# Condition load, fillers, weight comparison and batch 7's scaling moved between engines and places in a fused FFN kernel

**Profile.** The page is one execution under the profiler, slowest core; times in us unless marked ns, Lnnn a source line. Parts: engine busy times, 40 slices in busy tenths (PEclk is TensorE's granted clock), DMA queues, the critical chain, the costliest instruction groups (busy, mean ns, idle before and its releaser), DMA issues.

```text
span 177.9 us, 1712 instructions
## 1 busy us (share of the span) xinstructions
PE 171.1 (96%) x563; PEld 119.2 (67%) x563; DVE 116.8 (66%) x133; ACT 60.7 (34%) x155; POOL 23.9 (13%) x24
## 2 busy tenths in 40 slices
PE   6899999999959999999999999999999999999994
PEld 2669997777625458768775666667765655768883
DVE  1657799999799988784449988436174532533433
ACT  2140464993501357797200998701100000000000
POOL 3000019329920640000000000000000000000000
PEclk9969999999999999999999999999999999999999
DMA  5999999999980199995492111112573013122334
GB/s 162 288 222 223 224 225 214 215 281 280 227 160 0 16 309 294 223 315 204 136 370 83 59 59 59 63 64 112 167 303 120 0 63 118 41 79 96 142 138 157
DMA packets 30984, 28.96 MB, mean 163 GB/s; under 512 B 1520, under 2 KB 22272, under 8 KB 30976
## 3 DMA queue, kind: packets, MB, share of 16 engines
q1 hardware_dynamic: 30304, 28.58, 61.3%
q10 hardware_dynamic: 608, 0.28, 0.8%
q0 software_dynamic: 64, 0.00, 0.0%
HBM read 20.47 MB, written 8.39 MB: 162 GB/s over the span
## 4 chain that ended last, share of the span: by engine, by line
PE 82%; SPq 6%; DVE 4%; DMA 4%; issue 2%; ACT 1%
PE out_ps L677 32%; PE hid_ps L714 8%; PE hid_ps L630 6%; PE hid_ps L615 6%; PE hid_ps L643 6%; PE hid_ps L663 6%; PE hid_ps L651 6%; PE hid_ps L608 6%; PE hid_ps L670 6%; DMA x_in<-in_x 4%; DVE xT L351 2%; SPq L189 2%; DVE x_sum L383 1%; SPq L203 1%; SPq L205 1%
## 5 line engine op out<-in xcount | busy, mean ns | idle before, releaser
L677 PE MATMUL out_ps<-wT_lo,hid 128*128 128x512 f32 (+1 forms) x128 | 57.1, 447 | 0.0
L677 PE MATMUL out_ps<-wT_hi,hid 128*128 128x512 f32 (+1 forms) x128 | 49.5, 388 | 0.0
L296 ACT ACTIVATE xT<-xT,coef,q_scale 128x256 f32<-128x256 f32 x64 | 33.2, 590 | 8.6 <-DVE coef L385 8.2
L467 DVE SCALAR_TENSOR_TENSOR x_res<-out_ps,x_res 128x512 f32<-128x512 f32 x31 | 21.2, 685 | 18.4 <-PE out_ps L677 18.4
L351 DVE STREAM_TRANSPOSE xT<-x_in 128x1024 f32<-128x1024 f32 x15 | 30.6, 2048 | 3.9 <-DMA x_in<-in_x 3.9
L677 PEld LDWEIGHTS out_ps<-wT_hi,hid 128*128 128x128 f32 x128 | 24.1, 188 | 8.9 <-issue 4.5
L677 PEld LDWEIGHTS out_ps<-wT_lo,hid 128*128 128x128 f32 x128 | 24.1, 188 | 7.8 <-issue 2.4
L307 ACT ACTIVATE junk<-xT,q_emb 128x256 bf16<-128x256 f32 x40 | 19.8, 496 | 18.3 <-DVE xT L351 18.3
L714 PE MATMUL hid_ps<-xT,w_sb 128*128 128x512 f32 x32 | 14.1, 600 | 0.2 <-ACT xT L296 0.2
L630 PE MATMUL hid_ps<-t_sum,s_mix 128*128 128x512 f32 x24 | 11.3, 595 | 2.0 <-issue 2.0
L714 PEld LDWEIGHTS hid_ps<-xT,w_sb 128*128 128x128 f32 x32 | 9.8, 309 | 4.1 <-ACT xT L296 0.5
(11 more groups left out here) (66 smaller groups left out, 174.8 us busy)
## 6 DMA issues: line engine op xcount, KB each, us to landing
x_res<-in_x SPq DMA_DIRECT2D x4, 2048.0 KB, 9.6
out<-x_res SPq DMA_DIRECT2D x31, 256.0 KB, 2.0
x_in<-in_x SPq DMA_DIRECT2D x28, 256.0 KB, 7.1
w_sb<-in_L_cond_W SPq DMA_DIRECT2D x4, 256.0 KB, 6.6
x_res<-in_L_ffn_weight SPq DMA_DIRECT2D x4, 256.0 KB, 6.6
x_res<-in_L_ffn_rram_variation SPq DMA_DIRECT2D x4, 256.0 KB, 6.8
w_sb<-in_L_cond_W SPq DMA_DIRECT2D x1, 512.0 KB, 4.2
x_in<-in_x SPq DMA_DIRECT2D x4, 128.0 KB, 5.6
```

What stands on the lines that cost most here:

```text
L296: nc.scalar.activation(part, part, ACT.Identity, bias=coef[:, n, k:k + 1], scale=q_scale[:, n, k:k + 1]).then_inc(s_xs, 1)
L467: nc.vector.scalar_tensor_tensor(x_res[:, g % 2, c], out_ps[i % 4][:], SC_X, x_res[:, g % 2, c], ALU.mult, ALU.add).then_inc(s_out, 1)
L677: mm = nc.tensor.matmul(bank[:, cols], hid[:, g % 2, k, c * P:(c + 1) * P], w[:, k, cols], start=(k == 0 and w is wT_lo), stop=(k == KD - ...
```

**Old kernel.**

| | before |
|---|---|
| median of 3 runs | 179.79 us (179.71 to 180.47) |
| profiled execution: its time, its span | 179.71 us, 177.9 us |
| TensorE matmul busy | 171.1 us (96%), 563 instructions |
| VectorE busy | 116.8 us (66%) |
| ScalarE busy | 60.7 us (34%) |
| GpSimd busy | 23.9 us (13%) |
| chain that ended last | TensorE 82% of the span, SyncE's queue 6%, VectorE 4%, DMA 4% |
| idle of TensorE ahead of batches 2 and 3 (line 714) | 0.2 us, ended by ScalarE's scaling |
| cores' granted TensorE clock, mean | 0.99 |

**Reference program.**

```python
# x: (16, 256, 512), cond: (16, 256), W3: (256, 512), W2, weight, rram: (512, 512)
q_emb = relu(cond @ W3 + b3)
v_sum = sum(x, axis=1, keepdims=True)
h     = relu((256 * x + v_sum) * q_emb[:, None, :] @ W2 + b2)
h_q   = where(h > 0.33, 0.5, 0)          # ternary; h is never negative
w_q   = where(weight > 0.2, 0.6, where(weight < -0.2, -0.6, 0))
out   = x + einsum('bsd,od->bso', h_q, w_q + rram)
```

**Change tried.** The condition is loaded into both halves of its tile of 32 rows, from two queues, as their first transfer, and the memset of the tile is dropped. The fillers go from 10 and 5 to 8 and 4. The sum of the first half of batch 0 moves from VectorE to ScalarE, in four pieces. ScalarE sums batch 5 in place of batch 6, VectorE the other way round. The weight is loaded ahead of pair 3 and compared behind the transpose of batch 4. VectorE scales batch 7, in four pieces, and the token sums follow it at once, ahead of quantize(1, 2) and (1, 3). The product of batches 2 and 3 runs its first two feature chunks over all four outputs, starting each when its piece is scaled. Some operations of the stage behind, and of the projection of group 0, change places.

```diff
@@ -49,7 +49,7 @@
     TOK = 2 * N
     PAIRS = B // 2
     SLOTS = 3
-    WARM, WARM_2 = 10, 5
+    WARM, WARM_2 = 8, 4
     TH_X, SC_X = 0.33, 0.5
     TH_W, SC_W = 0.2, 0.6
 
@@ -70,7 +70,7 @@
     LAST = GROUPS - 1
     TILES = 8
 
-    VECTOR_SUMS = (0, 1, 2, 3, 5, 7)
+    VECTOR_SUMS = (0, 1, 2, 3, 6, 7)
     SCALAR_SUMS = tuple(n for n in range(B) if n not in VECTOR_SUMS)
 
     ctx = ExitStack()
@@ -129,7 +129,6 @@
         s_x_in = [sem(f"x_in_loaded{p}") for p in range(PAIRS)]
         s_x_res = [sem(f"x_res_loaded{g}") for g in range(GROUPS)]
         s_stored = [sem(f"stored{g}") for g in range(GROUPS)]
-        s_cond_zero = sem("cond_zeroed")
         s_cond = sem("cond_loaded")
         s_b2 = sem("b2_loaded")
         s_b3 = sem("b3_loaded")
@@ -142,12 +141,14 @@
         s_q_ps = sem("q_product_ready")
         s_q = sem("q_ready")
         s_q_scale = sem("q_scaled")
-        s_part = sem("first_batch_part_done")
+        s_part = sem("first_batch_part_transposed")
+        s_part_sum = sem("first_batch_part_summed")
         s_tr = sem("batch_transposed")
         s_sum = sem("batch_summed")
         s_coef = sem("coef_ready")
         s_acc = sem("coef_summed")
         s_xs = sem("batch_piece_scaled")
+        s_xs_last = sem("batch7_piece_scaled")
         s_th = sem("threshold_ready")
         s_mix_done = sem("weight_sum_ready")
         s_tsum = sem("token_sum_ready")
@@ -196,6 +197,7 @@
                     sp.wait_ge(s_out, g * TILES + c + 1)
                     sp.dma_start(out_tiles[g * TILES + c], x_res[:, g % 2, c]).then_inc(s_stored[g], DMA)
 
+            sp.dma_start(cond_in[0:B], cond).then_inc(s_cond, DMA)
             sp.dma_start(w3_sb[:], w3_chunks).then_inc(s_w3, DMA)
             load_first(sp, 0, (0, 2))
             load_first(sp, 1, (0, 2))
@@ -206,10 +208,10 @@
                              x_split[0, q, :, NB:2 * NB]).then_inc(s_x_in[0], DMA)
             load_pair(1)
             load_pair(2)
+            for q in range(QUADS):
+                sp.dma_start(w_in[q * BLK:(q + 1) * BLK], weight_split[q]).then_inc(s_w, DMA)
             sp.wait_ge(s_tr, 1)
             load_pair(3)
-            for q in range(QUADS):
-                sp.dma_start(w_in[q * BLK:(q + 1) * BLK], weight_split[q]).then_inc(s_w, DMA)
             for q in range(QUADS):
                 sp.dma_start(r_in[q * BLK:(q + 1) * BLK], rram_split[q]).then_inc(s_r, DMA)
             load_res(0)
@@ -278,13 +280,18 @@
 
         @block.scalar
         def _(act):
-            act.wait_ge(s_cond_zero, 1)
-            act.dma_start(cond_in[0:B], cond).then_inc(s_cond, DMA)
+
+            act.dma_start(cond_in[B:BLK], cond).then_inc(s_cond, DMA)
             load_first(act, 0, (1, 3))
             load_first(act, 1, (1, 3))
             act.wait_ge(s_warm, 1)
             nc.scalar.activation(act_warm[:], warm[0:1, 0:1], ACT.Relu)
 
+            act.wait_ge(s_part, 1)
+            for k in range(KD):
+                part = slice(0, HALF * BLK)
+                nc.scalar.activation(junk[:, k, part], xT[:, 0, k, part], ACT.Identity,
+                                     accum_out=x_part[:, k:k + 1]).then_inc(s_part_sum, 1)
             act.wait_ge(s_q, 2)
             nc.scalar.mul(q_scale[:], q_emb[:], float(N)).then_inc(s_q_scale, 1)
             act.wait_ge(s_q_scale, 1)
@@ -319,10 +326,9 @@
             for n in range(4):
                 scale_summed(n)
             sum_and_scale(4)
-            scale_summed(5)
-            sum_and_scale(6)
+            sum_and_scale(5)
+            scale_summed(6)
             copy_p1(1, 0)
-            scale_summed(7)
             copy_p1(1, 1)
             for h, cols in enumerate(COLS):
                 act.wait_ge(s_wT, h + 1)
@@ -353,7 +359,6 @@
                     x_in[:, p % SLOTS, b * NB:(b + 1) * NB].rearrange("p n (r j) -> p n j r", r=BLK)).then_inc(s_tr, 1)
 
             def prepare_first():
-                parts = (x_part[:], x_sum[:])
                 for h in range(2):
                     cols = slice(h * HALF * BLK, (h + 1) * HALF * BLK)
                     dve.wait_ge(s_x_first[h], DMA * QUADS)
@@ -361,16 +366,17 @@
                         xT[:, 0, :, cols].rearrange("p j (n t) -> p n j t", t=BLK),
                         x_in[:, 0, h * HALF:(h + 1) * HALF].rearrange("p n (r j) -> p n j r", r=BLK)
                     ).then_inc(s_part, 1)
-                    dve.wait_ge(s_part, 2 * h + 1)
-                    nc.vector.tensor_reduce(parts[h], xT[:, 0, :, cols], AX.X, ALU.add).then_inc(s_part, 1)
-                dve.wait_ge(s_part, 4)
-                nc.vector.tensor_tensor(x_sum[:], x_part[:], x_sum[:], ALU.add).then_inc(s_sum, 1)
+                dve.wait_ge(s_part, 2)
+                nc.vector.tensor_reduce(x_sum[:], xT[:, 0, :, cols], AX.X, ALU.add).then_inc(s_part, 1)
                 dve.wait_ge(s_q_ps, 1)
                 dve.wait_ge(s_b3, DMA)
                 nc.vector.tensor_tensor(q_emb[:], q_ps.rearrange("p m b -> p b m"),
                                         b3_col[:].unsqueeze(1).broadcast_to([P, B, KD]), ALU.add).then_inc(s_q, 1)
                 dve.wait_ge(s_q, 1)
                 nc.vector.tensor_scalar(q_emb[:], q_emb[:], 0.0, None, ALU.max).then_inc(s_q, 1)
+                dve.wait_ge(s_part, 3)
+                dve.wait_ge(s_part_sum, KD)
+                nc.vector.tensor_tensor(x_sum[:], x_part[:], x_sum[:], ALU.add).then_inc(s_sum, 1)
                 dve.wait_ge(s_sum, 1)
                 dve.wait_ge(s_q, 2)
                 nc.vector.tensor_tensor(coef[:, 0], x_sum[:], q_emb[:, 0], ALU.mult).then_inc(s_coef, 1)
@@ -391,7 +397,8 @@
 
             def token_sums_12(g):
                 s = g % 2
-                dve.wait_ge(s_xs, KD * (4 * g + 4))
+                dve.wait_ge(s_xs, KD * (7 if g == 1 else 4 * g + 3))
+                dve.wait_ge(s_xs_last, KD)
                 if g > 1:
                     dve.wait_ge(s_p[5], 2 * (g - 1))
                 nc.vector.tensor_tensor(t_sum[:, 0], xT[:, s, 0:2, TOK:], xT[:, s, 0:2, 0:TOK],
@@ -473,9 +480,8 @@
                 nc.vector.transpose(wT[:, :, COLS[h]].rearrange("p j (n t) -> p n j t", t=BLK),
                                     w_in[:, rows].rearrange("p n (r j) -> p n j r", r=BLK)).then_inc(s_wT, 1)
 
-            nc.vector.memset(cond_in[:], 0.0).then_inc(s_cond_zero, 1)
             nc.vector.memset(warm[:], 0.0).then_inc(s_warm, 1)
-            dve.wait_ge(s_cond, DMA)
+            dve.wait_ge(s_cond, 2 * DMA)
             for q in range(QUADS):
                 nc.vector.transpose(condT[q * BLK:(q + 1) * BLK],
                                     cond_in[:, q * CQ:(q + 1) * CQ].rearrange("p (r j) -> p j r", j=KC)
@@ -491,25 +497,30 @@
             quantize(0, 2)
             quantize(0, 3)
             transpose_batch(4)
-            prepare(5)
-            quantize(1, 0)
-            transpose_batch(6)
             dve.wait_ge(s_w, QUADS * DMA)
             nc.vector.tensor_scalar(w_gt, w_in, TH_W, SC_W, ALU.is_gt, ALU.mult).then_inc(s_wq, 1)
             dve.wait_ge(s_wq, 1)
             nc.vector.tensor_scalar(w_in, w_in, -TH_W, SC_W, ALU.is_lt, ALU.mult).then_inc(s_wq, 1)
+            transpose_batch(5)
+            prepare(6)
+            quantize(1, 0)
             quantize(1, 1)
             prepare(7)
+            dve.wait_ge(s_coef, len(VECTOR_SUMS))
+            for k in range(KD):
+                part = xT[:, 1, k, TOK + N:]
+                nc.vector.tensor_scalar(part, part, q_scale[:, 7, k:k + 1], coef[:, 7, k:k + 1],
+                                        ALU.mult, ALU.add).then_inc(s_xs_last, 1)
+
+            token_sums_12(1)
             quantize(1, 2)
             quantize(1, 3)
-
-            dve.wait_ge(s_th, 1)
-            token_sums_12(1)
-            c11(1, 0)
-            c11(1, 1)
             token_sum_3(1)
             sum_16(1, 0)
+            dve.wait_ge(s_th, 1)
+            c11(1, 0)
             token_sum_4(1)
+            c11(1, 1)
             transpose_weight(0)
             sum_167(1, 0)
             c22(1, 0)
@@ -521,18 +532,17 @@
             sum_167(1, 1)
             c22(1, 1)
             finish(0, 0)
+            c21(1, 1)
             transpose_batch(9)
             finish(0, 1)
             finish(0, 2)
-            c21(1, 1)
             transpose_batch(10)
             finish(0, 3)
+            c12(1, 1)
             finish(0, 4)
             transpose_batch(11)
-            finish(0, 5)
-            c12(1, 1)
-            finish(0, 6)
-            finish(0, 7)
+            for c in range(5, TILES):
+                finish(0, c)
 
             for g in (2, 3):
                 token_sums_12(g)
@@ -597,7 +607,7 @@
 
             def p1(g, j):
                 u = 2 * (g - 1) + j
-                pe.wait_ge(s_xs, KD * (4 * g + 2))
+                pe.wait_ge(s_xs, KD * (6 if g == 1 else 4 * g + 1))
                 if g == 1:
                     pe.wait_ge(s_cls_hid, KD + j + 1)
                 elif j == 0:
```

(26 more changed lines are left out.)

**Predicted.** TensorE was taken to set the end, with about 2.4 us of stops before the first store and no gap behind the first projection. 0.25 + 0.2 + 2.02 - 0.3 gave about 2.2 us, so 177.6 us, range 176.7 to 179.1.

**Effect.** The kernel needs nearly the same time, 0.43% less.

| | before | after |
|---|---|---|
| median of 22 runs | 179.45 us (178.52 to 180.47) | 178.59 us (177.51 to 180.08) |
| ratio, 95% interval | | 0.9957 (0.9936 to 0.9978) |
| profiled execution: its time, its span | 179.71 us, 177.9 us | 178.19 us, 176.4 us |
| VectorE busy | 116.8 us | 115.3 us |
| GpSimd busy | 23.9 us | 24.8 us |

The kernel gained 0.86 us by the medians, and the profiled executions lie 1.52 us apart. The pair of traces thus shows more than the change is worth.

What follows compares the result with a forecast made beforehand.

Steps and rivals of the forecast that it cites:

- TensorE's stop for the two token sums: Ahead of line 630: TensorE's 2.02 us idle goes, as both token sums take about 2.4 us together, ending near 47.
- the slower comparison: Weight's comparison slowed by GpSimd's mixing beside it: VectorE runs 1 us late and about half the gain is lost.
- TensorE as the path up to about 48.6 us: Before p6: the quantize ends near 47.7 us, before TensorE is free at about 48.6.
- the 0.2 us saved on TensorE ahead of the product of batches 2 and 3: Ahead of line 714: batches 2 and 3 no longer wait for the last scaled piece, so 0.2 us idle goes.
- The start, 0.25 us: Up to batch 1: q product up to 1 us earlier, but batch 1 begins when scaled, at 19.85 us; 0.25 us gained.
- 0.3 us given back at the first projection: First projection: low weights come only about 1.3 us forward, so TensorE waits there about 0.3 us.
- Fewer fillers and a clock left at 0.50: Batch 0's product: clock stays at 0.50, its 7.6 us double, time about 184 us; the strongest way to a slower kernel.

**Why the prediction had the side right and the size wrong.**

Forecast was 2.2 us of gain, to 177.6 us; measured were 0.86 us, 178.59 us, inside the range of 176.7 to 179.1. The main cause of the outcome: what the stage behind batch 1 loses is time in which VectorE and GpSimd wait for each other, and by the medians the change took away only about half of it. With GpSimd's operations between 25 and 50 us cut to 4 columns of 128, the kernel before fell from 179.45 to 177.57 us, by 1.9, and the changed kernel from 178.59 to 177.8, by 0.8. The difference of those losses is 1.1 us. With the cut in both, the ratios to the kernel before were 0.9902 and 0.9911, with intervals of 0.3% to each side: nothing of the change's worth can be measured then, though a gain of up to some 0.6 us is not excluded.

- **TensorE's stop for the two token sums, 2.02 us ahead of the first product that needs them (p6), would go: the term that was mis-sized.** The sums did shorten: the first fell from 2.26 to 1.23 us, as GpSimd was done before it. But the 2.02 us were one execution's. In two others with the old order of work behind batch 1 (the kernel before with 8 and 4 fillers, and with the changed start) the first sum took 1.29 and 1.30 us, the second 2.17, and TensorE stopped for 1.07 us. And the stop did not go: it was 0.58 us in the profiled execution of the changed kernel, 1.53 with its fillers back and 1.54 with the old start. The length of a sum depends on when VectorE arrives within a GpSimd operation of 1.25 us.
- **The same waits turned up elsewhere.** The two halves of the comparison now run while GpSimd mixes W2's blocks: 1.24 and 1.77 us in the profiled execution, about 1.76 each in two others, against 1.20 and 1.23 before. Batch 6's coefficient took 0.42, 1.07 and 1.17 us in three executions, against 0.16 alone. That is 0.8 to 2.1 us put back on VectorE's program; set against that, batch 7's coefficient, 1.14 us before, took 0.33 or 0.16. The prediction named the slower comparison as the way in which half the gain would be lost, with 1 us, but put it at nothing in its sum; the coefficient it did not name. With GpSimd's operations cut the token sums started at 44.59 us, where the forecast had them (44.5); with them, at 45.85.
- **TensorE as the path up to about 48.6 us: missed.** It was free at 48.6 us, as forecast, but the quantize (the comparison with the threshold) that had been moved behind the token sums ended near 49.0 and not 47.7, and p6 started at 49.15. VectorE worked without a stop from the last quantize of batches 0 and 1 to that point, so the 0.2 us saved on TensorE ahead of the product of batches 2 and 3 did not lie on the path there. That is read off the chain of this one execution.
- **The start, 0.25 us because batch 1 begins when it is scaled: the reason failed, the size may hold.** Batch 1 was scaled at 19.40 us and its product started at 20.32, behind batch 0's product, so the start and length of batch 0's product do count. With the changed start alone the kernel took 178.79 us, ratio 0.9971 (0.9947 to 0.9995): about 0.5 us less, with an interval of 0.1 to 1 us that holds the 0.25.
- **0.3 us given back at the first projection: too small.** From the first p6 to group 2's first product the old order took 32.0 to 32.1 us in four executions, the new one 32.5, 32.5 and 32.9. So 0.4 to 0.9 us went. In the profiled execution nearly all of the 0.4 lies ahead of the first projection, where TensorE waited for the low weights; where 0.9 us went, TensorE also waited for VectorE ahead of an earlier product.
- **Fewer fillers and a clock left at 0.50 as the way to a slower kernel: it did not come.** Fewer fillers alone gave 0.9993 (0.9965 to 1.0022), and the changed kernel with its fillers back 178.7 us. The 184 us named for this case are also less than their terms: 177.6 and 7.6 us make 185.2. But the speed of the start does bear on the gain. In the changed kernel 6 of 22 executions had a mean granted clock of 0.981 and a median of 179.5 us, the other 16 (0.99 to 1.00) one of 178.3; with its fillers back these were 179.3 and 178.1. In the kernel before, over 70 executions taken with the experiments, it was 179.7 against 179.3. So the change was worth about 1 us at the higher clock and 0.1 at the lower; why a slow start costs the new order more, no run shows.

The gap of 1.52 us between the two profiled executions was no measure either: the kernel with the changed work behind batch 1 and the old start took 179.83 us, ratio 1.0017 (0.9988 to 1.0046), where the traces had promised 1.5 us. How the 0.86 us divide between start and stage stays open: 0.5 us for the start alone and -0.3 for the stage alone add to 0.2, and only with the width of both intervals do they reach 0.86.

The Trainium skill, "SBUF — State Buffer", section "SBUF: two separate sides", says that VectorE (with two SBUF inputs or in a 2-port mode) and GpSimd lock a shared pair of ports for a whole instruction and the other one blocks. By that rule the wait is of the length of what remains of the other's instruction, whatever the own size; the traces agree, with up to 1.17 us for 4 elements per partition beside GpSimd operations of 1.25 us, and the reductions, with one SBUF input, stayed at 1.22 us all through.

**What to carry to other kernels.**

Moving a VectorE operation out of GpSimd's way is worth something only if what comes into GpSimd's way instead can stand it: list every VectorE operation that falls beside GpSimd after the move, and charge each of the kinds that grew here (the comparison, the coefficient, the token sums) with up to one GpSimd instruction; the reductions (1.22 us) and the transposes (2.0 to 2.1 us) hardly changed. To size such a move first, cut GpSimd's operations to a few columns and run both orders: here those runs show 1.9 us to be had in all. And a stop of TensorE read from one profile is one draw: in the old order the same stop was 2.02 us in one execution and 1.07 in two others, in the new one 0.58, 1.53 and 1.54.

**What the runs showed of the hardware that was not expected.**

- A tiny VectorE operation can cost as much as a large one: 128x4 took 0.16 us alone and 1.07 to 1.17 us beside GpSimd operations of 1.25 us. It works both ways: two GpSimd operations took 1.69 us alone, and 2.65 and 3.53 us when VectorE's comparison ran beside them.
- Batch 0's product took 7.61 to 9.10 us in the traces, and not by the number of fillers: 7.61 and 7.95 with 10 and 5, but also 8.52, 8.71 and 8.78; 8.11, 8.16, 8.74 and 9.10 with 8 and 4. It went with the execution's mean granted clock: 7.61 to 8.16 us in the four traces with 0.99 to 1.00, 8.52 to 9.10 in the five with 0.98. With the start alone the granted clock was 0.50 (1.2 GHz) from 9 to 15 us. There a window of 1 us held four matmul records, at 1.00 (2.4 GHz) six.
- The granted clock does not tell it all. In the trace after it is 1.00 from the start, yet from 12 to 14 us only four matmul records fell into each microsecond, and single ones of batch 0's product took 634 ns against a median of 397, as at 0.50. The Trainium skill, "TensorE: Matmul & The Clock Gate", section "What's actually happening", says that the number of slow matmuls at the start differs from run to run of one kernel. The lengths above are from one trace of each kernel and cannot show that by themselves; the 22 executions of the changed kernel, with mean granted clocks from 0.981 to 1.00, agree with it.

Windows of the trace after: length, busy time of TensorE, its weight load, VectorE, ScalarE and GpSimd (records), granted clock, DMA share, GB/s.

```profile
12.00:13.00 1.00, 1.00 (x4) 0.86 (x3) 0.00 (x0) 1.00 (x3) 0.00 (x0) 1.00 1.21 229
...
14.00:15.00 1.00, 1.00 (x6) 1.00 (x6) 1.00 (x1) 0.00 (x0) 0.00 (x0) 1.00 1.22 219
```

The same for TensorE alone in the kernel before with the new start alone:

```profile
14.00:15.00 1.00, 1.00 (x4) 0.50 1.21 229
15.00:16.00 1.00, 1.00 (x6) 0.94 1.22 225
```

Four records go with 0.50 in this trace; in the trace after, four stand beside a granted clock of 1.00.
